# A state-space mixer and a gated FFN on one core: the first loads and dt products in another order, constant products ahead of and between them, the last group's vector work in another order, and one FFN weight split moved

## The chip, the core and the metric

The kernel runs on one core of one Trainium2 chip. The metric is the device time of one execution in microseconds (us). A core has five engines with queues of their own: PE (TensorE, matrix products; its weight loads are shown as PEld), DVE (VectorE), ACT (ScalarE), POOL (GpSimd) and SP (SyncE, which here only issues transfers). They meet through semaphores: an instruction waits until a counter has reached a number, and adds to another counter when it is done.

## The reference, cut to what matters

```python
zxbcdt = hidden_states @ in_proj_w.T              # 1024 tokens x 512, in_proj_w has 18560 rows
gate, xBC, dt = ...                               # 8192, 10240 and 128 columns
xBC = silu(causal_conv4(xBC) + conv_b)            # x 8192, B 8x128, C 8x128
dt = softplus(dt + dt_bias); A = -exp(A_log)
# per chunk of the sequence, per head: (C B^T * exp(segment sums of A dt)) @ (x dt), plus D x
y = y * silu(gate)
y = y * rsqrt(mean over a group of 1024 of y*y + 1e-5) * norm_w      # 8 groups
x1 = layernorm(x + y @ out_proj_w.T)
out = layernorm(x1 + ((x1 @ gate_w.T) * (x1 @ up_w.T)) @ down_w.T)   # 1376 wide, int weights times scales
```

## The kernel before

All 1024 tokens stay in SBUF with features on the partitions (`x_hi`, `x_lo`). Every large product is three passes of reduced-precision matmuls: each operand is split into a rounded part (`_hi`, rounded by ACT) and the rest (`_lo`, a subtraction on POOL or DVE), and hi x hi, hi x lo, lo x hi are added in one PSUM bank. A product of 128 weight rows with half the tokens (512) is four 128-row slices (c = 0 to 3) times three passes, 12 matmuls of 512 columns. PSUM has the pairs of banks `ip`, `yp`, `df` and `tr`.

The program goes through these stages, each engine with its own list written out by hand:

1. The start. SP loads the 128 dt rows of the weight, the tokens in four slices for the first half (q = 0) and four for the second (q = 1), and the first B and C rows (`bc_pack[0]`, 1024 weight columns and 10 convolution numbers a partition). ACT rounds each as it lands (L567, L572, L580), DVE takes the rests of the tokens (L909), POOL those of the weights (L442, L448). PE makes the dt product of q = 0 and then of q = 1 (L1384, both into `ip`), waits for `w_lo`, and goes through the four units of the first B/C block (`project`, L1357). ACT and DVE take dt on from `ip` (Abs on L587, its partner on L916, Exp and Ln on L590 and L592).
2. Seven more B/C blocks with the group scores (L1406), the scan of dt, and the first x and gate blocks.
3. Eight groups of eight blocks (k = 0 to 63). In a block PE makes the projections of the next block (L1357), the scan products (`scan`, L1470, from `m_sb` and `xs`) and the transposes. ACT makes decay factors (`decay`, L666, into two alternating `df` banks, each free again when DVE's `score`, L1023, has read it), DVE the convolution taps (L926), `score`, `x_times_dt` (L1000), `gate` (L993) and `y_skip` (L1030), and POOL multiplies by the gate (`gated`, L498), first half of the tokens, then second.
4. At a group's end comes a burst: the output projection of this group for eight token tiles t of 128 tokens (L1533). Tile t needs two chunks of 12 matmuls, c = 2t and 2t + 1. A chunk needs `yt_hi` (ACT, `y_hi`, L676) and `yt_lo` (DVE, `rest`, L1038) in one of two alternating buffers. The norm of a tile is Square (ACT, L726), a sum over blocks (DVE, `sum_squares`, L1092), a one-column matmul (`sum_rows`, L1505), `mean_squares` (DVE, L1097), a power on POOL (L488), and `accumulate` (DVE, L1106), which also frees the tile's `ip` bank. In the last group (`final=True`) the chunks go in the order 0, 2, 1, 3, 4, ..., no other group's work follows, and each tile is also layer-normed (`moments`, L1158 to L1162; POOL, L431; `normalize`, L1167) and for t = 0 to 3 transposed (`turn_normed`, L1498) and split (`turned_hi`, L771 and L773; `turned_lo`, L1173).
5. The FFN: blocks 0 and 1 by `project`, nine by a scheme of seven half products, then the down product and the last norm. `gu_hi` and `gu_lo` (L750, L1179) split an FFN weight block. PE's first FFN product waits for `gu_lo(0, 0)` through `f_lo`, and so does the load of block 2 (`load_gu`, L376); the third product waits for `gu_lo(1, 1)`.

The wait that decides where the Square of the first tile and `y_hi` may start is one number, for both halves of the tokens: `act.wait_ge(y_mul, g * (2 * GB) + (2 * (b0 + 4) + FIRST))`. POOL adds one to `y_mul` for each half of a block.

## Time and profile before

| | |
|---|---|
| median of 3 runs | 1631.29 us (1630.95 to 1631.6) |
| profiled execution, its own time | 1632.15 us |
| its span, first to last instruction | 1630.3 us |
| busy: PE, PEld, DVE, ACT, POOL | 1612.3, 1285.7, 1317.4, 1002.0, 543.6 us |
| granted PE clock, mean | 0.998 |

Times in a trace count from the span's start. A matmul's row shows its own time from start to end, and matmuls overlap: what the engine needs for one is the distance from one start to the next. "[0.69 <-DVE red L1092]" behind a row is the idle time of the engine before it and what ended that.

### The profile page before, as it was taken

Reading aid. Unit: us, or ns where it says so; the run is one execution under the profiler, and the core shown is the slowest. Engines: PE = TensorE matmul, PEld = TensorE weight load, DVE = VectorE, ACT = ScalarE, POOL = GpSimd, SP = SyncE. Lnnn points to the kernel's source line nnn. Section 1 sums busy time; section 2 is a strip of 40 time slices with the busy share of each in tenths; the row PEclk is TensorE's granted clock in tenths of the full one; section 3 lists DMA queues with packets and bytes.
Section 4 is the critical chain, followed back from the end, with each engine's and each line's share of the span. In section 5 each row is a group of like instructions: output and inputs, shape, how many; then the busy total and the mean of one; then the engine's idle time right before and its main releaser. Section 6 shows DMA issues by size and latency. Waiting matters only on the chain.

```text
span 1630.3 us, 36031 instructions
## 1 busy us (share of the span) xinstructions
PE 1612.3 (99%) x10794; PEld 1285.7 (79%) x10794; DVE 1317.4 (81%) x2034; ACT 1002.0 (61%) x2020; POOL 543.6 (33%) x482
## 2 busy tenths in 40 slices
PE   8999999999999999999999999999999999899998
PEld 6777778787878788778877887788778877687876
DVE  5878887788778877887788778877887798787765
ACT  6557775577557755775577557755775477545421
POOL 3364342244224422442144214321432143225410
PEclk9999999999999999999999999999999999999999
DMA  4247552255225522552255315531552165012201
GB/s 172 88 141 205 142 140 78 71 136 139 83 66 139 140 84 60 140 140 88 56 138 144 90 52 139 148 88 51 141 148 84 44 150 154 14 33 71 65 27 39
DMA packets 75699, 168.13 MB, mean 103 GB/s; under 512 B 15376, under 2 KB 18064, under 8 KB 75536
## 3 DMA queue, kind: packets, MB, share of 16 engines
q1 hardware_dynamic: 75520, 167.05, 37.0%
q10 hardware_dynamic: 144, 0.66, 0.1%
q8 instruction: 17, 0.28, 0.1%
q14 instruction: 18, 0.15, 0.0%
HBM read 157.70 MB, written 9.96 MB: 103 GB/s over the span
## 4 chain that ended last, share of the span: by engine, by line
PE 94%; DVE 3%; issue 1%; ACT 1%; DMA 0%; SPq 0%; POOL 0%; POOLq 0%; DVEq 0%; ACTq 0%
PE ip L1357 48%; PE ip L1533 21%; PE yp L1470 9%; PE tr L1450 3%; PE ip L1638 3%; PE yp L1357 2%; PE df L1575 2%; PE tr L1575 1%; PE yp L1575 1%; PE ip L1575 1%; DVE xc L926 1%; PE yp L1505 1%; DVE red L1092 0%; PE df L1406 0%; PE tr L1406 0%
## 5 line engine op out<-in xcount | busy, mean ns | idle before, releaser
L1357 PE MATMUL ip<-x_hi,w_hi 128*128 128x512 f32 x1120 | 455.4, 407 | 1.2 <-POOL w_lo L448 0.8
L1357 PE MATMUL ip<-x_lo,w_hi 128*128 128x512 f32 x1120 | 444.0, 396 | 0.0
L1357 PE MATMUL ip<-x_hi,w_lo 128*128 128x512 f32 x1120 | 443.4, 396 | 0.0
L666 ACT ACTIVATE df<-cum_i,neg_cum_j 128x256 f32<-128x256 f32 (+3 forms) x1024 | 354.2, 385 | 81.5 <-DVE m_sb L1023 75.8
L926 DVE SCALAR_TENSOR_TENSOR xc<-ip,prm,xc 128x510 f32<-128x510 f32 (+2 forms) x432 | 321.9, 746 | 66.6 <-ACT xc L598 56.1
L422 POOL TENSOR_TENSOR w_lo<-w_raw,w_hi 128x1024 fp32r<-128x1024 f32 x71 | 156.1, 2199 | 364.9 <-ACT w_hi L577 364.9
L1023 DVE SCALAR_TENSOR_TENSOR m_sb<-df,g_sb 128x320 f32<-128x320 f32 x512 | 242.5, 485 | 42.0 <-ACT df L666 32.0
L1357 PEld LDWEIGHTS ip<-x_hi,w_hi 128*128 128x128 f32 x1120 | 210.9, 188 | 58.5 <-issue 11.6
L1357 PEld LDWEIGHTS ip<-x_hi,w_lo 128*128 128x128 f32 x1120 | 210.9, 188 | 51.0
L1357 PEld LDWEIGHTS ip<-x_lo,w_hi 128*128 128x128 f32 x1120 | 211.2, 189 | 45.7
L498 POOL TENSOR_TENSOR work<-work 128x512 f32 (+1 forms) x128 | 162.8, 1294 | 176.0 <-DVE work L1030 175.8
L1533 PE MATMUL ip<-wo_hi,yt_hi 128*128 128x512 f32 x512 | 203.5, 405 | 3.2 <-DVE yt_lo L1038 3.2
L1533 PE MATMUL ip<-wo_lo,yt_hi 128*128 128x512 f32 x512 | 199.6, 398 | 0.0
L1533 PE MATMUL ip<-wo_hi,yt_lo 128*128 128x512 f32 x512 | 199.5, 397 | 0.0
L676 ACT CAST yt_hi<-work 128x512 fp32r<-128x512 f32 x128 | 79.3, 620 | 180.5 <-PE ip L1533 174.9
L598 ACT ACTIVATE xc<-ip,prm 128x512 f32<-128x512 f32 x144 | 112.0, 778 | 83.4 <-PE ip L1357 83.3
L1470 PE MATMUL yp<-m_sb,xs 64*64 64x256 f32 (+3 forms) x4096 | 154.9, 300 | 0.7 <-DVE m_sb L1023 0.7
L1470 PEld LDWEIGHTS yp<-m_sb,xs 64*64 64x64 f32 x4096 | 120.4, 133 | 42.9 <-issue 24.1
L1092 DVE TENSOR_REDUCE red<-sq 128x128 f32<-128x1024 f32 x64 | 127.9, 1998 | 12.0 <-ACT sq L726 12.0
L488 POOL TENSOR_TENSOR inv<-ms,neg_half 128x2 f32<-128x2 f32 (+1 forms) x36 | 35.0, 973 | 296.3 <-DVE ms L1097 296.3
L643 ACT ACTIVATE work<-ip 128x512 f32<-128x512 f32 x128 | 75.3, 588 | 72.9 <-PE ip L1357 72.7
L1533 PEld LDWEIGHTS ip<-wo_hi,yt_hi 128*128 128x128 f32 x512 | 96.2, 189 | 27.0 <-DVE yt_lo L1038 3.6
(225 smaller groups left out, 2241.5 us busy)
## 6 DMA issues: line engine op xcount, KB each, us to landing
cum_i<-cum_scratch SPq DMA_DIRECT2D x512, 160.0 KB, 3.1
w_raw<-in_pack SPq DMA_DIRECT2D x64, 514.5 KB, 4.2
wo_raw<-out_pack SPq DMA_DIRECT2D x64, 257.0 KB, 2.7
w_raw<-gu_pack SPq DMA_DIRECT2D x11, 512.0 KB, 3.7
g_sb<-g_scratch SPq DMA_DIRECT2D x8, 640.0 KB, 5.2
g_scratch<-work SPq DMA_DIRECT2D x7, 640.0 KB, 3.2
w_raw<-bc_pack SPq DMA_DIRECT2D x8, 517.0 KB, 4.2
wo_raw<-down_pack SPq DMA_DIRECT2D x11, 256.0 KB, 2.6
```

The costliest lines, as they stand in the source:

```text
L422: pool.tensor_tensor(r(w_lo[:, par, 0:cols]), w_raw[:, par, 0:cols], w_hi[:, par, 0:cols], ALU.subtract).then_inc(w_lo_done, 1)
L498: pool.tensor_tensor(y_sb[:, bass.ds(kk, 1), o], x_act[:, par, o].unsqueeze(1), g_act[:, par, o].unsqueeze(1), ALU.mult).then_inc(y_mul, 1)
L598: act.activation(xq(buf), bank.rearrange("p (b t) -> p b t", b=PAIR), ACT.Identity, bias=prm[:, par, col + 4:col + 5], scale=prm[:, par, c ...
L666: last = act.activation(df[:, u % 2, cols], cum_i[:, q, h, half, cols], ACT.Exp, bias=neg_cum_j[:, 4 * q + c, head])
L676: act.copy(r(yt_hi[:, pos % 2, :, :]), y_sb[:, b0:b0 + 4, t * P:(t + 1) * P]).then_inc(yhi_done, 1)
L926: dve.scalar_tensor_tensor(o[:, :, s:], i[:, :, :L - s], prm[:, par, col + 3 - s:col + 4 - s], o[:, :, s:], ALU.mult, ALU.add).then_inc(co ...
L1023: dve.scalar_tensor_tensor(m_sb[:, u, :], df[:, u % 2, 0:SC], 1.0, g_sb[:, b, :], ALU.min, ALU.mult).then_inc(m_done, 1)
L1092: dve.tensor_reduce(red[:, t % 2, :], sq[:, :, :].rearrange("p k t -> p t k"), AX.X, ALU.add).then_inc(red_done, 1)
L1357: last = pe.matmul(bank, r(w[:, par, at:at + P]), r(x), start=(n == 0), stop=(n == 3 * KC - 1))
L1470: last = pe.matmul(yp[h * HD:(h + 1) * HD, p, q * L + c * Q:(q + 1) * L], xs[rows, par, 4 * q + c, h * HD:(h + 1) * HD], m_sb[rows, 2 * b ...
L1533: last = pe.matmul(ip[:, t % 2, :], r(y[:, pos % 2, i, :]), r(w[:, b0 + i, :]), start=(c % 2 == 0 and (i, n) == (0, 0)), stop=(c % 2 == 1 ...
L1575: last = pe.matmul(fold_bank(n, to), r(a[:, c * P:(c + 1) * P]), r(b(c)), start=(start and i == 0), stop=(i == 5), skip_group_check=True)
```

## The change

At the start: SP loads the first B/C block in two pieces, columns 0 to 511 between the two halves of the tokens, the others and `dtp` behind them. ACT and POOL split it in two pieces. PE makes the first B/C unit between the dt product of q = 0 and that of q = 1. The dt products go to `df`, so that `ip` is free. PE issues four products of constants (4 x 256 outputs, 32-bit floats, into `tr`, read by nobody) ahead of everything, one behind the first matmul of the dt product and two behind the second. ACT makes Exp and Ln of dt after the first convolution tap.

In the last group: DVE makes both `gate`s of the last block behind all its scores, and `x_times_dt` one score earlier. PE's chunk 0 waits for one gate only. `y_hi` and `square` wait for POOL's first half alone where the tile lies in the first half. ACT squares tile 0 before the `y_hi` of chunk 3, and DVE takes `rest` of chunk 3 after `sum_squares(0)`. `sum_squares(1)`, `mean_squares(0)`, `rest(4)` and `rest(5)` stand ahead of the `moments` of tile 0. `gu_lo(0, 0)` goes from tile 2 to tile 6, and `gu_lo(1, 1)` from ahead of `normalize(7)` to behind `turned_lo(5)`.

```diff
                 if q == 0:
-                    sp.dma_start(dtp[:, :], dt_pack[:, HID:HID + 2]).then_inc(dtp_in, 16)
-            sp.dma_start(w_raw[:, 1, :], bc_pack[0]).then_inc(raw_in[1], 16)
+                    sp.dma_start(w_raw[:, 1, 0:HID], bc_pack[0][:, 0:HID]).then_inc(first_in, 16)
+            sp.dma_start(w_raw[:, 1, HID:1034], bc_pack[0][:, HID:1034]).then_inc(raw_in[1], 16)
+            sp.dma_start(dtp[:, :], dt_pack[:, HID:HID + 2]).then_inc(dtp_in, 16)
...
+                if q == 0:
+                    act.wait_ge(first_in, 16)
+                    act.copy(r(w_hi[:, 1, 0:HID]), w_raw[:, 1, 0:HID]).then_inc(first_hi, 1)
...
-                act.wait_ge(y_mul, g * (2 * GB) + (2 * (b0 + 4) + FIRST))
+                act.wait_ge(y_mul, g * (2 * GB) + (2 * (b0 + 4) + FIRST - (1 if t < TT // 2 else 0)))
...
                     y_hi(g, 1, pos=2)
+                    square(g, 0)
                     y_hi(g, 3, pos=3)
-                    square(g, 0)
...
-                    gate(k + 1, 0, nxt)
+                    if not early:
+                        gate(k + 1, 0, nxt)
                     if not last:
                         score(k + 1, 0, 1)
+                        if early:
+                            x_times_dt(k + 1, 0, nxt)
                         score(k + 1, 1, 0)
                         if early:
-                            x_times_dt(k + 1, 0, nxt)
+                            x_times_dt(k + 1, 1, nxt)
                         score(k + 1, 1, 1)
-                        if early:
-                            x_times_dt(k + 1, 1, nxt)
                         score(k + 1, 2, 0)
                     if early:
                         score(k + 1, 2, 1)
                         score(k + 1, 3, 0)
                         score(k + 1, 3, 1)
+                        gate(k + 1, 0, nxt)
                     gate(k + 1, 1, nxt)
...
                 sum_squares(0)
+                if final:
+                    rest(g, 3)
                 for t in range(TT):
                     if final:
-                        if 0 < t < TT - 1:
...
+                        if t == 0:
+                            sum_squares(1)
+                            mean_squares(0, 1)
+                            rest(g, 4)
+                            accumulate(0)
+                            rest(g, 5)
...
-                        if t == 2:
+                        if t == TT - 2:
                             gu_lo(0, 0)
...
-            gu_lo(1, 1)
             normalize(TT - 1)
             turned_lo(TT // 2)
             turned_lo(TT // 2 + 1)
+            gu_lo(1, 1)
...
+            pe.sem_inc(ip_done, 2)
+            pe.wait_ge(pool_const, 2)
+            for _ in range(4):
+                pe.matmul(tr[0:4, 0, 0:L], ones[:, :], scan_ones, start=True, stop=True)
...
+                        for _ in range((1, 2, 0, 0)[c] if q == 0 and i == 0 else 0):
+                            pe.matmul(tr[0:4, 0, 0:L], ones[:, :], scan_ones, start=True, stop=True)
-                last.then_inc(ip_done, 1)
-            pe.wait_ge(w_lo_done, 2)
...
+                last.then_inc(dt_mm, 1)
+                if q == 0:
+                    pe.wait_ge(first_hi, 1)
+                    for i, (w, x) in enumerate(((w_hi, x_hi), (w_hi, x_lo), (w_lo, x_hi))):
+                        if i == 2:
+                            pe.wait_ge(first_lo, 1)
+                        for c in range(KC):
+                            last = pe.matmul(bc_bank(0), r(w[:, 1, c * P:(c + 1) * P]), r(x[:, c, 0:HALF]),
+                                             start=(i == 0 and c == 0), stop=(i == 2 and c == KC - 1))
+                    last.then_inc(ip_done, 1)
+            for j in range(1, 4):
+                if j == 2:
+                    pe.wait_ge(w_lo_done, 2)
                 project(1, j // 2, j % 2, bc_bank(j)).then_inc(ip_done, 1)
...
-                        pe.wait_ge(ip_free, read if final else read - 1)
+                        pe.wait_ge(ip_free, read - 1)
                         pe.wait_ge(yhi_done, g * (2 * TT) + 1)
-                    elif c == 2 and not final:
+                    elif c == 2:
                         pe.wait_ge(ip_free, read)
```

What stands on PE at the start of the program. Before, the dt product of q = 0, that of q = 1 and then the first B/C unit:

```order
L1384 MATMUL ip<-x_hi,w_hi 128x512 x4
L1384 MATMUL ip<-x_hi,w_lo 128x512 x4
L1384 MATMUL ip<-x_lo,w_hi 128x512 x4
L1384 MATMUL ip<-x_hi,w_hi 128x512 x4
L1384 MATMUL ip<-x_hi,w_lo 128x512 x4
L1384 MATMUL ip<-x_lo,w_hi 128x512 x4
L1357 MATMUL ip<-x_hi,w_hi 128x512
```

Now, at the same place (`tr<-sq,ones` is a constant product, `df<-` the dt product, `ip<-` the first B/C unit):

```order
L1368 MATMUL tr<-sq,ones 4x256 x4
L1407 MATMUL df<-x_hi,w_hi 128x512
L1410 MATMUL tr<-sq,ones 4x256
L1407 MATMUL df<-x_hi,w_hi 128x512
L1410 MATMUL tr<-sq,ones 4x256 x2
L1407 MATMUL df<-x_hi,w_hi 128x512 x2
L1407 MATMUL df<-x_hi,w_lo 128x512 x4
L1407 MATMUL df<-x_lo,w_hi 128x512 x4
L1418 MATMUL ip<-x_hi,w_hi 128x512 x4
L1418 MATMUL ip<-x_lo,w_hi 128x512 x4
L1418 MATMUL ip<-x_hi,w_lo 128x512 x4
L1407 MATMUL df<-x_hi,w_hi 128x512 x4
```

The first B/C unit has moved ahead of the second dt product, and seven constant products stand ahead of and inside the first.

What stands on DVE from the last block's two `y_skip`s (L1030) into the last burst, before:

```order
L1030 SCALAR_TENSOR_TENSOR work<-work,wo_raw,yp 128x8x64 x2
L1038 TENSOR_TENSOR yt_lo<-work,yt_hi 128x512 x2
L1092 TENSOR_REDUCE red<-sq 128x128
L1097 TENSOR_SCALAR ms<-yp 128x1
L1092 TENSOR_REDUCE red<-sq 128x128
L1106 SCALAR_TENSOR_TENSOR acc<-ip,inv,acc 128x512
L1158 BN_STATS stats<-acc 128x6
L1160 BN_AGGR mv<-stats 128x2
L1162 TENSOR_SCALAR var<-mv 128x1
L1038 TENSOR_TENSOR yt_lo<-work,yt_hi 128x512
L1097 TENSOR_SCALAR ms<-yp 128x1
L1038 TENSOR_TENSOR yt_lo<-work,yt_hi 128x512
```

Now, from the same `y_skip`s (L1039), where L1047 is `rest`, L1102 `sum_squares`, L1107 `mean_squares` and L1116 `accumulate`:

```order
L1039 SCALAR_TENSOR_TENSOR work<-work,wo_raw,yp 128x8x64 x2
L1047 TENSOR_TENSOR yt_lo<-work,yt_hi 128x512
L1102 TENSOR_REDUCE red<-sq 128x128
L1047 TENSOR_TENSOR yt_lo<-work,yt_hi 128x512
L1102 TENSOR_REDUCE red<-sq 128x128
L1107 TENSOR_SCALAR ms<-yp 128x1
L1047 TENSOR_TENSOR yt_lo<-work,yt_hi 128x512
L1116 SCALAR_TENSOR_TENSOR acc<-ip,inv,acc 128x512
L1047 TENSOR_TENSOR yt_lo<-work,yt_hi 128x512
L1177 BN_STATS stats<-acc 128x6
L1179 BN_AGGR mv<-stats 128x2
L1181 TENSOR_SCALAR var<-mv 128x1
```

The first reduction now has one `rest` ahead of it, and four `rest`s stand ahead of the first layer-norm statistics where there were two.

## Rows read from the trace of the kernel before

**Rows 1.** The page's first line: span and instructions.
```profile
span 1630.3 us, 36031 instructions
```
**Rows 2.** Waits of PE, whole span: total, times, longest, in us.
```profile
PE ip L1384 <- ACT x_hi L572: 5.4, 2, 4.9
PE ip L1533 <- DVE yt_lo L1038: 3.2, 3, 2.0
```
**Rows 3.** Timeline, 0 to 16 us: start, duration, engine, line, operation [idle before].
```profile
0.77 0.31 POOL L415 MEMSET sq<- 128x256 f32 x1
...
4.90 0.80 PE L1384 MATMUL ip<-x_hi,w_hi 128*128 128x512 f32 x1 [4.90 <-ACT x_hi L572]
...
6.15 2.48 PE L1384 MATMUL ip<-x_hi,w_hi 128*128 128x512 f32 x3 [0.45 <-ACT x_hi L572]
...
8.43 1.91 PE L1384 MATMUL ip<-x_hi,w_lo 128*128 128x512 f32 x4
...
10.48 0.62 ACT L572 CAST x_hi<-acc 128x512 fp32r<-128x512 f32 x1 [0.65 <-DMA acc<-hid_t]
...
11.31 1.10 PE L1384 MATMUL ip<-x_hi,w_hi 128*128 128x512 f32 x4
...
11.85 1.05 ACT L580 CAST w_hi<-w_raw 128x1024 fp32r<-128x1024 f32 x1 [0.76 <-DMA w_raw<-bc_pack]
...
12.98 2.01 POOL L448 TENSOR_TENSOR w_lo<-w_raw,w_hi 128x1024 fp32r<-128x1024 f32 x1 [7.41 <-ACT w_hi L580]
```
**Rows 4.** Chain that ended last, in order of time: start, duration, what.
```profile
15.04 5.89 PE ip L1357 x24
20.93 5.62 PE yp L1357 x24
...
34.99 1.24 PE df L1406 x16
```
**Rows 5.** The chain in the last burst.
```profile
1409.35 7.43 PE ip L1533 x24
...
1424.61 5.88 PE ip L1533 x24
```
**Rows 6.** Timeline of PE in the last burst.
```profile
1393.55 0.77 PE L1470 MATMUL yp<-m_sb,xs 64*64 64x192 f32 x16 [0.68 <-DVE m_sb L1023]
...
1403.84 0.38 PE L1505 MATMUL yp<-ones,red 128*128 128x1 f32 x2 [0.69 <-DVE red L1092]
...
1417.15 0.48 PE L1533 MATMUL ip<-wo_hi,yt_hi 128*128 128x512 f32 x1
...
1424.61 0.50 PE L1533 MATMUL ip<-wo_hi,yt_hi 128*128 128x512 f32 x1 [0.98 <-DVE yt_lo L1038]
```
**Rows 7.** Timelines of POOL, ACT and DVE in the last burst.
```profile
1396.03 2.53 POOL L498 TENSOR_TENSOR work<-work 128x512 f32<-128x512 f32 x2
...
1400.23 0.62 ACT L676 CAST yt_hi<-work 128x512 fp32r<-128x512 f32 x1 [1.01 <-PE ip L1533]
...
1401.84 1.95 DVE L1092 TENSOR_REDUCE red<-sq 128x128 f32<-128x1024 f32 x1 [0.26 <-ACT sq L726]
...
1407.60 0.69 DVE L1158 BATCH_NORM_STATS2 stats<-acc 128x6 f32<-128x512 f32 x1
...
1408.62 0.68 DVE L1038 TENSOR_TENSOR yt_lo<-work,yt_hi 128x512 fp32r<-128x512 f32 x1
```
**Rows 8.** Busy time in one later tile: us, then each engine with its instructions.
```profile
1430.86:1437.19 6.33, 6.33 (x34) 5.14 (x32) 5.88 (x10) 3.31 (x6) 1.10 (x2) 1.00 0.00 1
```
**Rows 9.** Timelines of DVE and PE where the FFN begins.
```profile
1452.01 1.22 DVE L1179 TENSOR_TENSOR w_lo<-w_raw,w_hi 128x1024 fp32r<-128x1024 int32 x1
...
1454.55 1.28 DVE L1173 TENSOR_TENSOR x_lo<-tr,x_hi 128x512 fp32r<-128x512 f32 x2
...
1456.88 0.48 PE L1357 MATMUL ip<-x_hi,w_hi 128*128 128x512 f32 x1
```

**Rows 10.** The page's transfers: count, KB each, median us from issue to landing.
```profile
w_raw<-gu_pack SPq DMA_DIRECT2D x11, 512.0 KB, 3.7
```

More of the change, by code:

```diff
@@ L579, in _ @@
             act.wait_ge(raw_in[1], 16)
-            act.copy(r(w_hi[:, 1, :]), w_raw[:, 1, 0:1024]).then_inc(w_hi_done, 1)
+            act.copy(r(w_hi[:, 1, HID:1024]), w_raw[:, 1, HID:1024]).then_inc(w_hi_done, 1)
             act.wait_ge(dtp_in, 16)
@@ L585, in _ @@
             for q in range(2):
-                act.wait_ge(ip_done, q + 1)
-                act.activation(dt_e[:, q * HALF:(q + 1) * HALF], ip[:, q, :], ACT.Abs,
+                act.wait_ge(dt_mm, q + 1)
+                act.activation(dt_e[:, q * HALF:(q + 1) * HALF], df[:, q, :], ACT.Abs,
                                bias=dtp[:, 0:1]).then_inc(dt_act, 1)
-            act.wait_ge(dt_act, 3)
-            act.activation(dt_e[:, :], dt_e[:, :], ACT.Exp, scale=-1.0).then_inc(dt_act, 1)
-            act.wait_ge(dt_act, 4)
-            act.activation(dt_l[:, :], dt_e[:, :], ACT.Ln, bias=ones[:, 0:1]).then_inc(dt_act, 1)
             def tap0(seq, c, bank, buf, col, par):
@@ L632, in _ @@
             tap0(2, 0, bc_bank(0), 0, 0, 1)
+            act.wait_ge(dt_act, 3)
+            act.activation(dt_e[:, :], dt_e[:, :], ACT.Exp, scale=-1.0).then_inc(dt_act, 1)
+            act.wait_ge(dt_act, 4)
+            act.activation(dt_l[:, :], dt_e[:, :], ACT.Ln, bias=ones[:, 0:1]).then_inc(dt_act, 1)
             conv_bc(1, 1)
@@ L1085, in one @@
                     rest(g, 1, pos=2)
-                    rest(g, 3, pos=3)
             def burst(g, final=False):
@@ L1109, in burst @@
                 sum_squares(0)
+                if final:
+                    rest(g, 3)
                 for t in range(TT):
                     if final:
-                        if 0 < t < TT - 1:
-                            rest(g, 2 * t + 2)
-                        mean_squares(t, 1)
-                        if 0 < t < TT - 1:
-                            rest(g, 2 * t + 3)
-                        if t + 1 < TT:
-                            sum_squares(t + 1)
-                        accumulate(t)
-                        if t == 2:
+                        if t == 0:
[4 more added lines that the diff above has]
+                            rest(g, 5)
+                        else:
+                            if 1 < t < TT - 1:
+                                rest(g, 2 * t + 2)
+                            mean_squares(t, 1)
+                            if 1 < t < TT - 1:
+                                rest(g, 2 * t + 3)
+                            if t + 1 < TT:
+                                sum_squares(t + 1)
+                            accumulate(t)
+                        if t == TT - 2:
                             gu_lo(0, 0)
@@ L1383, in _ @@
                             pe.wait_ge(x_lo_done, q * KC + c + 1)
-                        last = pe.matmul(ip[:, q, :], r(w[:, 0, c * P:(c + 1) * P]), r(x[:, c, q * HALF:(q + 1) * HALF]),
+                        last = pe.matmul(df[:, q, :], r(w[:, 0, c * P:(c + 1) * P]), r(x[:, c, q * HALF:(q + 1) * HALF]),
                                          start=(i == 0 and c == 0), stop=(i == 2 and c == KC - 1))
-                last.then_inc(ip_done, 1)
-            pe.wait_ge(w_lo_done, 2)
-            for j in range(4):
-                if j < 2:
-                    pe.wait_ge(ip_free, j + 1)
+                        for _ in range((1, 2, 0, 0)[c] if q == 0 and i == 0 else 0):
[13 more added lines that the diff above has]
+                    pe.wait_ge(w_lo_done, 2)
                 project(1, j // 2, j % 2, bc_bank(j)).then_inc(ip_done, 1)
```

15 lines of the change are left out of this document (10 added, 5 removed).

## The prediction

> **What bounds the kernel now.** I read the page first, then the waits of PE, then the timelines of the two places where PE waits. PE is the bound: of the span of 1630.3 us [rows 1] its busy time, 1612.3 in the table above, leaves 18. Nearly all of that lies in two places. At the start PE stands still until 4.90 us and once more behind the first matmul, 5.4 us in two waits; in the last burst it waits 3.2 us for `yt_lo` [rows 2]. Everything between follows PE's own pace, so what the change does to the 1370 us of blocks between them costs and gives nothing: the looser waits on `y_mul` there release engines on which PE does not wait.
>
> The reader is to see two more losses that are no waits. Four 512-column matmuls take 1.91 us from 8.43 but 1.10 us from 11.31 [rows 3], and later 24 take 5.62 us, 0.234 each [rows 4]: until some time between 8.43 and 11.31 PE ran at the lower of its two clock levels (1.2 GHz), with 0.43 us from start to start instead of 0.23. The same happens in the last burst behind the 2.0 us wait: 24 matmuls take 7.43 us there and 5.88 us fifteen microseconds on [rows 5], 1.55 us more.
>
> **The start.** The end of this stage is the start of the second B/C unit. Before, the two dt products and the first unit are done at 15.04 + 5.89/2 = 17.99 us [rows 4]; of this 15.04 is set by the transfer of the whole first B/C block, its rounding (11.85, 1.05 us) and its rest on POOL (12.98, 2.01 us) [rows 3].
>
> Now the same 36 matmuls stand in another order. The fourth token slice is unchanged: its matmul started one slow distance ahead of 8.43, at 8.0 [rows 3]. With PE at the full clock from there, that one and the eight behind it take 9 x 0.234 = 2.1, to 10.1; the first B/C unit 2.8, to 12.9; the dt product of q = 1 2.8, to 15.7. That is 2.3 us sooner. Is each operand there? The first weight half is one 256 KB load placed ahead of the q = 1 tokens. What such a load costs is bounded by 11.85 against 10.48: the block of twice that size landed 1.37 us behind the last tokens [rows 3], so 0.7 us. It lands near 8.1, is rounded by 8.7 (0.62 us as a 512-column cast) and has its rest by 10 (half of 2.01, up to 1.3); the rest is wanted at 10.1 + 8 x 0.234 = 12.0, 2 us later. The last q = 1 tokens were rounded at 11.1, now at 11.8; wanted at 12.9. The second weight half lands as before, its rest is there by 13.8, and the third unit wants it at 18.5. If this cover were gone, each microsecond late would be one lost. Exp and Ln, moved behind the first tap, are hidden by the three B/C units that PE still has in front of it, and `dtp` is wanted only by the same dt chain: nothing.
>
> **The constant products.** The trace has none of this shape. The nearest are the group scores, 32-bit floats: eight matmuls (16 records), 1280 columns, in 1.24 us at the full clock [rows 4]. If each pair runs side by side, 640 columns pass one after another, 1.94 ns a column and 0.50 us for 256; if not, 0.25. If it ran as the other matmuls do, half of 0.234, 0.12. At the lower clock these double. I take 0.50 and 1.0, as the number format is that of the scores. The Trainium skill (FP8 and Floating Point Precision, TensorE Precision Notes) says that true FP32 goes through the array in four passes; by it 256 columns are an estimated 0.43 us at 2.4 GHz and 0.85 at 1.2, and the start would give 2.2 us instead of the 2.1 below. The first four can start when POOL's fill of `sq` ends at 1.1 [rows 3] and last to 5.1 at the most, 0.2 behind the 4.90 of before. PE is then busy from 1.1. Before, the clock rose 3.5 to 6.4 us behind the first matmul [rows 3]; the same from 1.1 gives 4.6 to 7.5. I take 7: first dt matmul 5.1, one constant to 6.5, the second dt matmul to 6.9 (its tokens allowed 6.15), two constants to 8.0, then the third, and the fourth at 8.2 instead of 8.0. So the start gives 2.3 - 0.2 = **2.1 us**.
>
> **The last burst.** I follow PE, DVE, ACT and POOL from the last scan. PE waits 0.68 us for the last score [rows 6]. A `gate`, an operation like the `rest` of 0.68 us [rows 7], stood between the first two scores, and behind it two ACT decays for each `df` bank; behind all scores it releases that chain, of which ACT's decays keep part: 0.4 us. Chunk 0 starts at 1394.3 - 0.4 = 1393.9, and needs only the gate that is done by 1393.7. Chunks take 2.92 each (1394.3 to 1400.2, where ACT was released by the second [rows 7]): three end at 1402.7.
>
> POOL's two halves take 2.53 us from 1396.03 [rows 7]; ACT now waits for the first half only, 1397.0 with 0.3 of the shift. `y_hi` and Square take 1.6 together (1400.23 to 1401.84 [rows 7]) and the first reduction 1.95: 1400.6. Its column sum is wanted at 1402.7, so the 0.69 us wait at 1403.84 [rows 6] goes. Then `rest(3)` beside the next Square (1.0), reduction to 1403.7, mean, `rest(4)` to 1404.4, POOL's power beside it, `accumulate(0)` to 1405.2; chunk 3 ends at 1405.8. So chunk 4 need not wait either: the 2.0 us wait and the 1.55 us of lower clock [rows 2, 5] go.
>
> The stall is not all gone. `rest(5)` needs a buffer that chunk 3 frees, and ends at 1407.1. Behind it on DVE: `moments` (1407.60 to 1408.62, 1.0 [rows 7]), mean 0.1, reduction 1.95, accumulate 0.65, normalize 0.45, `moments` 1.0, and only then `rest(6)` 0.65: 1412.9. PE ends chunks 4 and 5 at 1405.9 + 5.9, and with sums and transposes would start chunk 6 at 1412.15. So a new wait of 0.8 us, with chunk 6 at 1413.0 against 1417.15 [rows 6]: 4.15 us.
>
> From chunk 6 to chunk 8 before took 7.46 us (1417.15 to 1424.61, with a wait of 0.98 [rows 6]); DVE had `gu_lo(0, 0)` there, the 1.22 us operation of [rows 9]. Without it a tile takes 6.3, DVE busy 5.88 [rows 8]: 1.15 us. Later tiles had that pace before. The burst gives 4.15 + 1.15 = **5.3 us**.
>
> **The FFN splits.** `gu_lo(0, 0)` now makes DVE's tile 6 about 7.0 us instead of 5.9, so tile 7's normalization comes about 1 later; its chain has slack. `gu_lo(1, 1)` moves behind the two `turned_lo`s, which ended at 1455.75: 1.15 more is 1456.9, and PE wants it at 1456.88 [rows 9]. I charge 0.1, between 0 and 1.
>
> **Sum.** 2.1 + 5.3 - 0.1 = 7.3 us. The span becomes 1623.0; the profiled execution, 1632.15 before, 1624.85. It stands 0.86 above the median of the runs, which becomes 1631.29 - 7.3 = **1624.0**.
>
> **The rivals.** (A) The clock does not rise sooner: the constant products, only four weight columns wide, could count for little. Then at 1.0 each they delay the third token slice to 9.0 and the fourth to 9.4, the clock rises near 10.9 as before, and the B/C unit ends near 17.8: the start gives 0.2, the total 5.4, 1625.9. For it: after 4.90 PE worked with small gaps, and the lower clock still lasted beyond 8.43 [rows 3]. Against: the full clock came once those gaps had ended, and now PE has almost none from 1.1 on. The Trainium skill (TensorE: Matmul & The Clock Gate, What's actually happening) has a throttled default that activity releases, and says the number of slow matmuls varies from run to run; that fits the two episodes here and would spread the runs between my case and this. Chance 0.2.
>
> (B) The burst keeps a long wait: DVE has little slack, and if the new wait before chunk 6 is over 2 us instead of 0.8, the clock falls again, as it did behind the 2.0 us wait and not behind 0.98. Price 1.2 + 1.55: total 4.6, 1626.7. Against: the chain to `rest(6)` has only terms with rows. Chance 0.12.
>
> (C) The handover to the FFN costs 1 us: 1625.0. Chance 0.06.
>
> (D) Slower. `gu_lo(0, 0)` also releases the load of FFN block 2, now issued some 21 us later in the burst, and ACT's conversion of that block stands ahead of `turned_hi(4)`. In the old times: issue 1448.1, landing 3.7 later [rows 10], conversion 1.05, at 1452.9, when ACT is first wanted at about 1453. Each further microsecond stops ACT, then PE. It takes a landing of 11 us to eat the 7.3; 7 us would cost 3 and a fall of the clock. Chance 0.02. That the change does nothing, since another wait closes both gaps, I give 0.02.
>
> **Chances and range.** My own case has 0.58, with 1623.2 to 1624.8 (0.2 us at the start by the clock, 0.8 of burst wait gone or doubled). Cases A to C reach to 1626.7; I take 1622.7 to 1626.4. A measurement of this kernel can tell about 0.2%, 3.3 us, from no change: faster 0.94, same 0.04, slower 0.02.
>
> **What would show it.** The second B/C unit starts at 15.7 to 16.0, the matmuls behind the fourth token slice are 0.23 apart; PE's wait for `w_lo` is gone; in the burst one wait for `yt_lo` of 0.8 ahead of chunk 6 and none ahead of chunks 3, 4 and 8; no 24 matmuls over 7 us; the third FFN product waits under 0.3. Matmuls 0.43 apart behind 8.2 would show A, a second long wait B, an idle ACT ahead of `turned_hi(4)` D. The prediction is wrong if the gap moves to a place where I saw slack, the dt chain or the first B/C taps above all.

## The result and the profile after

The changed kernel takes 1627.29 us in the median of 15 runs (1626.86 to 1628.45), the kernel before 1631.79 beside it (1630.22 to 1633.23): ratio 0.9974, 95% interval 0.9966 to 0.9982. That is 4.5 us less where 7.3 were forecast, and 0.9 above the range. The profiled execution has a span of 1626.0 us against 1630.3 [rows 1].

In PE's waits (total, times, longest) the two long ones of [rows 2] are gone, and new ones stand among them:

```profile
PE tr L1368 <- POOL neg_half L417: 1.7, 1, 1.7
PE ip L1380 <- DVE xc L935: 1.1, 1, 1.1
PE ip L1566 <- DVE yt_lo L1047: 0.7, 2, 0.4
PE ip L1380 <- issue: 0.7, 1, 0.7
PE df L1407 <- ACT x_hi L577: 0.7, 2, 0.5
PE tr L1483 <- DVE work L996: 0.6, 1, 0.6
```

The reader is to see the 1.1 us for `xc`, which no wait of before answers to. To find where time came and went I cut both traces at five places that are the same work in both, and read one start at each. For all kernels of this study:

| kernel | second B/C unit starts | from there to ACT's `wo_hi` of block 56 | from there to the first chunk of the last burst | to the transpose of tile 6 | to the first fold product | span |
|---|---|---|---|---|---|---|
| before | 17.96 | 1278.01 | 98.28 | 58.16 | 25.86 | 1630.3 |
| changed | 16.05 | 1279.00 | 99.10 | 52.98 | 26.84 | 1626.0 |
| r1_changed (the same again) | 16.49 | 1278.54 | 99.28 | 53.00 | 26.86 | 1626.2 |
| e1_start | 15.62 | 1278.76 | 98.01 | 58.19 | 25.84 | 1628.4 |
| e2_last | 17.68 | 1278.40 | 99.85 | 53.74 | 25.84 | 1627.6 |
| e3_noconst | 18.60 | 1278.09 | 99.44 | 52.98 | 26.83 | 1627.9 |
| e4_gu11 | 16.03 | 1278.77 | 99.41 | 53.00 | 26.97 | 1626.2 |
| e5_short | 15.78 | 1278.29 | 97.91 | 53.28 | 26.81 | 1624.1 |
| r2_short (e5_short again) | 16.39 | 1278.15 | 97.91 | 53.28 | 26.93 | 1624.7 |
| e6_pad | 18.09 | 1278.10 | 99.79 | 58.17 | 25.86 | 1632.1 |
| e7_pad20 | 16.55 | 1278.60 | 98.62 | 52.97 | 27.08 | 1625.8 |
| e8_best | 15.88 | 1277.96 | 97.95 | 54.41 | 25.86 | 1624.0 |
| e9_gu2 | 16.55 | 1277.88 | 97.92 | 54.04 | 25.85 | 1624.2 |
| e10_gu3 | 16.61 | 1277.95 | 97.91 | 54.11 | 25.84 | 1624.4 |

Each row is one execution. The three kernels with the old start show how far a column moves without an edit in its stretch: 17.68 to 18.09 at the second B/C unit. From the first fold product (a product of the FFN's nine blocks) to the end it is 151.9 to 152.1 us in every kernel. The changed kernel against before: the start gives 1.91, the stretch behind it takes 0.99 back, the stretch before the burst 0.82, the burst gives 5.18, the handover to the FFN takes 0.98. Together 4.30, the difference of the spans.

**The start**, where [rows 3] had the slow matmuls (start, duration, engine, line, operation):

```profile
1.68 3.21 PE L1368 MATMUL tr<-sq,ones 128*4 128x256 f32 x8 [1.68 <-POOL neg_half L417]
5.12 0.50 PE L1407 MATMUL df<-x_hi,w_hi 128*128 128x512 f32 x1 [0.23 <-ACT x_hi L577]
...
8.55 1.10 PE L1407 MATMUL df<-x_hi,w_lo 128*128 128x512 f32 x4
...
16.05 0.39 PE L1380 MATMUL ip<-x_hi,w_hi 128*128 128x512 f32 x1
```

Four matmuls take 1.10 us from 8.55, where the first four behind the fourth slice took 1.91: full clock. The first weight halves come in time, and nothing waits for `w_lo`.

**Behind it, the scan of dt.** Up to the scan itself the whole gain is there: DVE begins it at 110.36 us, before at 112.27. Then come SP's rows (issue start, duration):

```profile
110.40 3.19 SPq L330 DMA_DIRECT2D cum_scratch<-red  x4
113.63 2.17 SPq L332 DMA_DIRECT2D wo_raw<-out_pack  x1
115.85 8.01 SPq L338 DMA_DIRECT2D cum_scratch<-work  x8
127.50 3.63 SPq L323 DMA_DIRECT2D cum_i<-cum_scratch  x8
```

and ACT's, where the first decay waits for the last of these transfers:

```profile
133.31 1.28 ACT L674 ACT_TABLE_LOAD   x1 [2.08 <-DMA cum_i<-cum_scratch]
134.61 1.35 ACT L674 ACTIVATE df<-cum_i,neg_cum_j 128x256 f32<-128x256 f32 x4
```

Before, the last of SP's rows and the first of ACT's were:

```profile
129.12 3.63 SPq L322 DMA_DIRECT2D cum_i<-cum_scratch  x8
```

```profile
134.17 1.28 ACT L666 ACT_TABLE_LOAD   x1 [1.04 <-DMA cum_i<-cum_scratch]
```

The gain shrinks from 1.91 at the scan to 1.62 at SP's first `cum_i` load and 0.86 at the table load: 0.3 is lost in SP's issues and 0.76 between the last issue and its landing. PE's work now runs up against this chain. Its rows:

```profile
137.90 1.10 PE L1483 MATMUL tr<-ident,work 128*128 128x128 f32 x8 [0.62 <-DVE work L996]
139.70 0.49 PE L1380 MATMUL ip<-x_hi,w_hi 128*128 128x512 f32 x1 [0.71 <-issue]
```

and before:

```profile
140.61 0.49 PE L1357 MATMUL ip<-x_hi,w_hi 128*128 128x512 f32 x1 [0.40 <-issue]
```

That product starts 5.09 us behind the first decay now and 5.14 before (the first decay stood at 135.47), so PE follows ACT here, and the 0.9 us that are left at this place are left at block 56 too.

**Block 57**, ACT and then DVE and PE:

```profile
1302.65 1.34 ACT L674 ACTIVATE df<-cum_i,neg_cum_j 128x256 f32<-128x256 f32 x4
1307.14 0.71 ACT L674 ACTIVATE df<-cum_i,neg_cum_j 128x192 f32<-128x192 f32 x2 [3.15 <-issue]
```

```profile
1307.88 0.49 DVE L1032 SCALAR_TENSOR_TENSOR m_sb<-df,g_sb 128x320 f32<-128x320 f32 x1 [2.42 <-ACT df L674]
```

```profile
1310.95 0.50 PE L1380 MATMUL ip<-x_hi,w_hi 128*128 128x512 f32 x1 [1.09 <-DVE xc L935]
```

ACT has four of six decays done and stands still for 3.15 us with nothing to wait for. The score, the taps and PE follow late. Before, ACT stood still 1.33 us a few instructions further, ahead of the scaling of `wo_raw`, which nobody wanted soon:

```profile
1303.56 2.07 ACT L666 ACTIVATE df<-cum_i,neg_cum_j 128x256 f32<-128x256 f32 x6
...
1308.70 0.72 ACT L695 ACTIVATE wo_raw<-wo_raw 128x512 f32<-128x512 f32 x1 [1.33 <-issue]
```

**The burst**: PE's first two waits in it:

```profile
1406.19 0.47 PE L1566 MATMUL ip<-wo_hi,yt_hi 128*128 128x512 f32 x1 [0.20 <-DVE acc L1116]
1413.07 0.50 PE L1566 MATMUL ip<-wo_hi,yt_hi 128*128 128x512 f32 x1 [0.41 <-DVE yt_lo L1047]
```

where before it had

```profile
1409.35 0.51 PE L1533 MATMUL ip<-wo_hi,yt_hi 128*128 128x512 f32 x1 [2.01 <-DVE yt_lo L1038]
```

The granted clock is full through the whole burst now; before it stood at the lower level from 1410.1 to 1413.6 us.

**The handover**: POOL and DVE, against [rows 9]:

```profile
1450.02 0.74 POOL L538 TENSOR_TENSOR work<-work,w_raw 128x256 f32<-128x256 f32 x1
1450.83 1.59 POOL L540 TENSOR_TENSOR work<-w_raw,work 128x256 f32<-128x256 f32 x1
```

```profile
1450.58 1.26 DVE L1198 TENSOR_TENSOR w_lo<-w_raw,w_hi 128x1024 fp32r<-128x1024 int32 x1
```

```profile
1452.46 1.05 ACT L839 CAST w_sums<-work 128x1024 fp32r<-128x1024 f32 x1 [2.15 <-POOL work L540]
```

POOL's last sum takes 1.59 us beside DVE's split, where it took 0.73 before:

```profile
1456.00 0.73 POOL L535 TENSOR_TENSOR work<-w_raw,work 128x256 f32<-128x256 f32 x1
```

ACT waits for it, and `turned_hi(6)` stands behind it on ACT. So it is in this execution; the experiments show that the price does not hang on this one row.

### The profile page after: what moved, and what is told of

It reads as the page before. It is cut to its first block, busy times and chain, and to the rows that moved or that the text cites. A ratio compares the mean times of both kernels' runs of the same rounds, so it can differ in the third digit from the quotient of the medians.

```text
span 1626.0 us, 36141 instructions
## 1 busy us (share of the span) xinstructions
PE 1612.7 (99%) x10808; PEld 1284.8 (79%) x10808; DVE 1317.4 (81%) x2034; ACT 1000.6 (62%) x2021; POOL 544.2 (33%) x483
## 4 chain that ended last, share of the span: by engine, by line
PE 89%; DVE 4%; POOL 1%; issue 1%; ACT 1%; SPq 1%; DMA 1%; DVEq 0%; ACTq 0%; POOLq 0%
PE ip L1380 44%; PE ip L1566 21%; PE yp L1503 9%; PE ip L1671 3%; PE tr L1483 3%; PE yp L1380 2%; PE df L1608 2%; PE tr L1608 1%; PE yp L1608 1%; PE ip L1608 1%; DVE xc L935 1%; PE yp L1538 1%; DVE red L1102 1%; DVE m_sb L1032 0%; SPq L338 0%
## 5 line engine op out<-in xcount | busy, mean ns | idle before, releaser
L1102 DVE TENSOR_REDUCE red<-sq 128x128 f32<-128x1024 f32 x64 | 127.8, 1998 | 9.3 <-ACT sq L735 9.3
L1566 PEld LDWEIGHTS ip<-wo_hi,yt_lo 128*128 128x128 f32 x512 | 96.5, 188 | 23.5
```

The costliest lines, as they stand in the source:

```text
L1102: dve.tensor_reduce(red[:, t % 2, :], sq[:, :, :].rearrange("p k t -> p t k"), AX.X, ALU.add).then_inc(red_done, 1)
L1566: last = pe.matmul(ip[:, t % 2, :], r(y[:, pos % 2, i, :]), r(w[:, b0 + i, :]), start=(c % 2 == 0 and (i, n) == (0, 0)), stop=(c % 2 == 1 ...
```

## The experiments

### One half of the change at a time, and the constants

e1_start is the kernel before with every edit of the start and none of the rest. 

> The kernel before with the start edits alone (first loads, order of the first products, dt products in df, Exp and Ln later, seven constant products). Theory: the start itself gives 1.9 us at the second B/C unit, as in the changed kernel (16.05 against 17.99), and 1.0 of it is lost at the first decay of block 0, which waits for cum_i behind SP's chain of cum_scratch stores and loads (134.61 against 135.47, 0.9 left). If ACT's idle time of 3.1 us in block 57, which stands where the instructions are issued and not behind a semaphore, belongs to where ACT's code lies (the start edits move it), it comes here too and PE is 0.3 us later than before from 1312 on: span 1630.0 to 1630.6. Rival 1, the 3.1 us is chance of one execution: span 1629.4, ratio 0.9995. Rival 2, the whole start gain reaches the end: span 1628.4, ratio 0.9988.

Measured: 1630.23 us beside 1631.76, ratio 0.999 (0.9981 to 0.9999), span 1628.4. The span fits rival 2, but not because the whole gain of the start came through: here the start gives 2.34, the stretch behind it takes 0.75 back, and 0.27 comes at the burst's start, 1.9 in all. So the loss behind the scan is there, a little smaller than I had it. The part on ACT fell: its stall is 0.9 us, at the `wo_raw` scaling:

```profile
1306.58 0.72 ACT L703 ACTIVATE wo_raw<-wo_raw 128x512 f32<-128x512 f32 x1 [0.89 <-issue]
```

So the long stall comes with the other half of the change. That half alone is e2_last. 

> The kernel before with the last group's order alone, both FFN weight splits left where they were. Theory: the burst gives what the changed kernel shows there less what gu_lo(0, 0) costs in tile 2: chunk 6 starts 4.3 us sooner than 1417.15 and chunk 8 3.2 to 4.3 sooner, the rest of the 5.3 comes only with the moved split; the handover to the FFN loses nothing, so the span is 1626.0 to 1627.1, ratio 0.9975 with 1.0 of split cost counted. Rival: gu_lo(0, 0) cost nothing of its own once the stall is gone, and the handover keeps it all: 5.3, span 1625.0, ratio 0.9968. ACT's idle time without a semaphore in block 57 should be the 1.3 us of before, since ACT's code ahead of it hardly moves; if it is 3.1 there, its size does not hang on the start edits.

Measured: 1628.95 beside 1631.76, ratio 0.9982 (0.9973 to 0.9991), span 1627.6. The span lies 0.5 above my range. The stall is the longest of all, against my guess that this half would leave it alone, and the column of the burst's start reads 99.85:

```profile
1308.91 0.71 ACT L666 ACTIVATE df<-cum_i,neg_cum_j 128x192 f32<-128x192 f32 x2 [3.90 <-issue]
```

The table prices the splits: unmoved, the burst takes 53.74 instead of 52.98 and the handover 25.84 instead of 26.84. Moving them gives 0.76 and costs 1.00 (against the changed kernel).

e3_noconst takes the seven constant products out of the changed kernel. 

> The changed kernel without its seven constant products. Theory: without them PE is idle until 4.90 and the clock rises near 10 as before, so that the first dt product loses what it won: the second B/C unit starts at 17.4 to 17.9 instead of 16.05. The first decay then comes at 135.5 instead of 134.6, and the span is 0.9 us longer, 1626.9, ratio to before 0.9979. Rival 1: the clock rises as early without them, since PE's first matmul still stands at 4.90 and the later order alone gives the gain: 16.05 and an unchanged span of 1626.0. Rival 2: the loss at the start is 1.8 and all of it reaches the end, 1627.8.

```diff
-            pe.wait_ge(pool_const, 2)
-            for _ in range(4):
-                pe.matmul(tr[0:4, 0, 0:L], ones[:, :], scan_ones, start=True, stop=True)
...
-                        for _ in range((1, 2, 0, 0)[c] if q == 0 and i == 0 else 0):
-                            pe.matmul(tr[0:4, 0, 0:L], ones[:, :], scan_ones, start=True, stop=True)
```

Measured: 1628.85 beside 1631.76, ratio 0.9981 (0.9972 to 0.999), span 1627.9. PE's start:

```profile
8.82 1.91 PE L1404 MATMUL df<-x_hi,w_lo 128*128 128x512 f32 x4
10.53 1.91 PE L1404 MATMUL df<-x_lo,w_hi 128*128 128x512 f32 x4
12.23 1.85 PE L1413 MATMUL ip<-x_hi,w_hi 128*128 128x512 f32 x4
13.92 1.08 PE L1413 MATMUL ip<-x_lo,w_hi 128*128 128x512 f32 x4
...
18.60 0.39 PE L1377 MATMUL ip<-x_hi,w_hi 128*128 128x512 f32 x1
```

Behind the fourth token slice twelve matmuls run at the lower clock, and the second B/C unit starts at 18.60, later even than before and than my 17.4 to 17.9. The whole gain of the start hangs on the constants: 2.0 to 3.0 us against the 15.62 to 16.61 of the nine other runs with them and the changed kernel. Of the 2.55 us against the changed kernel 1.9 reach the span, near rival 2 (1627.8) and not the 0.9 that I expected, as the stretch behind the start is 0.9 shorter with a late start (1278.09).

### Is it the place in ACT's code?

In the built program ACT's instructions can be numbered, waits and register steps included, the first as 0. The change adds one at the start and ten in the group loop, run in every group: eight for the wait on `y_mul` ahead of Square, and two register steps for the looser wait ahead of `y_hi`, whose number now differs between tiles. With those numbers the stalled instruction is 575 in before (the scaling) and in e2_last (the fifth decay), 576 in e1_start (the scaling) and in the changed kernel, e3_noconst and e4_gu11 (the fifth decay). e5_short gives the group loop its old code back. 

> The changed kernel, with ACT's looser y_mul waits and the new wait ahead of Square in the last group alone; the group loop's code is that of before again, 10 instructions shorter than in the changed kernel. Theory: in all kernels so far with the 10 extra instructions ACT stands still 3.1 to 3.9 us in block 57 without a semaphore, and in the two without them 0.9 and 1.3, always at the 575th or 576th instruction of its program: the code behind that place is not there when ACT first comes to it. With the short loop the place falls on the wo_raw scaling again: 0.9 to 1.3 us, PE waits for no xc in block 57, and the span is 1.2 us shorter than the changed kernel's, 1624.8; the start and the burst unchanged. Rival: the long stall belongs to the last group's edits themselves (their waits), or to the load of the queues, and stays over 3 us: span 1626.

```diff
-                act.wait_ge(y_mul, g * (2 * GB) + (2 * (b0 + 4) + FIRST - (1 if t < TT // 2 else 0)))
+                act.wait_ge(y_mul, g * (2 * GB) + (2 * (b0 + 4) + FIRST - (1 if isinstance(g, int) and t < TT // 2 else 0)))
...
             def square(g, t):
                 act.wait_ge(red_done, g * TT + (t + 1))
-                act.wait_ge(y_mul, (g + 1) * (2 * GB) + (FIRST - (1 if t < TT // 2 else 0)))
+                if isinstance(g, int):
+                    act.wait_ge(y_mul, (g + 1) * (2 * GB) + (FIRST - (1 if t < TT // 2 else 0)))
```

Measured: 1626.05 beside 1631.37, ratio 0.9965 (0.9951 to 0.9978), span 1624.1. The stall went where the theory had it:

```profile
1306.52 0.72 ACT L703 ACTIVATE wo_raw<-wo_raw 128x512 f32<-128x512 f32 x1 [1.05 <-issue]
```

and the table's column has 97.91 us instead of 99.10. The span is 0.7 below my 1624.8, since the stretch behind the start was 0.71 shorter than in the changed kernel's execution, without an edit there. The reverse is e6_pad, which adds only that wait to the kernel before. 

> The kernel before with nothing but the new wait on y_mul ahead of each Square, which never has to wait there in the group loop; it makes ACT's code 8 instructions longer ahead of the last group's loop, and no work changes place. Theory: the 575th instruction is now the last decay of the last scores of block 57 or the register step behind it instead of the wo_raw scaling, it is reached 1 to 2 us sooner, and the stall is 2 to 3 us; PE then waits for xc in block 57 and the span is 0.3 to 1.2 us longer than before, ratio 1.0002 to 1.0007 (at the edge of what the runs tell; the trace decides). Rival: code length has nothing to do with it, stall 1.3, span 1630.3.

```diff
                 act.wait_ge(red_done, g * TT + (t + 1))
+                act.wait_ge(y_mul, (g + 1) * (2 * GB) + (FIRST - (1 if t < TT // 2 else 0)))
                 act.activation(sq[:, :, :], y_sb[:, :, t * P:(t + 1) * P], ACT.Square).then_inc(sq_done, 1)
```

Measured: 1633.91 beside 1631.37, ratio 1.001 (1.0001 to 1.002), span 1632.1. Eight waits that never wait make the kernel slower, by an interval that just leaves out 1:

```profile
1303.80 1.79 ACT L666 ACTIVATE df<-cum_i,neg_cum_j 128x256 f32<-128x256 f32 x5
1308.93 0.37 ACT L666 ACTIVATE df<-cum_i,neg_cum_j 128x128 f32<-128x128 f32 x1 [3.33 <-issue]
```

Five decays run, the sixth stalls, and it is number 575 again. I had its place right and its price too low: PE lost 1.5 (99.79 against 98.28) and the span 1.8, where I gave 0.3 to 1.2. e7_pad20 pushes the place further forward. 

> The kernel of e5_short with 20 increments of a semaphore that nobody waits for at the end of ACT's burst in the group loop, so that ACT's code ahead of the last group's loop is 20 instructions longer. Each costs ACT well under 0.1 us where it has slack of 1 us and more. Theory: the stall stays at the 575th or 576th instruction, which is now the third pair of decays of block 57, reached near 1300.8 instead of 1307. In all six kernels the stall ended 12.1 to 12.8 us behind the wo_hi cast of block 56, however early it began; if that holds, it lasts 5 to 7 us here and PE loses 3 to 5 us, span 1628 to 1630. If the fetch begins when ACT comes to the place, it lasts 3 to 4 us, PE loses 1 to 2. Rival: no dependence on the place in the code, a stall of 1 to 1.3 and the span of e5_short.

```diff
+                if not final:
+                    for _ in range(20):
+                        act.sem_inc(pad, 1)
```

Measured: 1627.19 beside 1631.37, ratio 0.9973 (0.9962 to 0.9983), span 1625.8.

```profile
1283.12 1.36 ACT L675 ACTIVATE df<-cum_i,neg_cum_j 128x256 f32<-128x256 f32 x4 [1.26 <-issue]
...
1305.05 2.09 ACT L675 ACTIVATE df<-cum_i,neg_cum_j 128x256 f32<-128x256 f32 x6 [2.20 <-issue]
```

The second of these is the stall. It is now ahead of the first of the six decays, number 576: the place holds a third time, though I had looked for it 2 us sooner. Its length fits neither of my two guesses. It ends 9.9 us behind the `wo_hi` of block 56 instead of 12.1 to 12.8, so there is no fixed arrival, and it lasts 2.2 us, not 3 to 4. The 1.26 us at the end of the burst before are no second stall: ACT stands still there in every group of this kernel, 1.62 to 1.65 us in the other six where the kernel before has 0.27 to 0.29, so 1.35 us are the twenty increments themselves, 0.07 each.

```profile
1119.57 1.36 ACT L675 ACTIVATE df<-cum_i,neg_cum_j 128x256 f32<-128x256 f32 x4 [1.62 <-issue]
```

The changed kernel and the short loop were then run once more, on one chip. 

> The changed kernel once more, beside e5_short's kernel on the same chip. Theory: ACT stands still 3 to 4 us at the fifth decay of the last six in block 57 in this execution too, from block 56's wo_hi cast to the burst's first chunk PE takes 99.1 to 99.9 us, and the median is 1.0 to 1.5 us above that of the kernel with the short loop. Rival: the long stall was an accident of the executions looked at; then 97.9 here.

> e5_short's kernel once more, beside the changed kernel. Theory: stall of 0.9 to 1.3 us at the wo_raw scaling, 97.9 us from block 56's wo_hi cast to the burst's first chunk, median 1625.8 to 1626.3. Rival: equal medians within 0.3 us.

Measured: 1627.44 against 1626.38 us (ratios to before 0.9973, 0.9962 to 0.9984, and 0.9966, 0.9952 to 0.9979; single runs overlap slightly, 1626.52 to 1627.99 and 1625.37 to 1626.74). The stalls are 3.33 and 1.31 us, at the same two instructions, and the column reads 99.28 and 97.91. It is not an accident of one execution.

### The handover, and a kernel with all of it

e4_gu11 puts only `gu_lo(1, 1)` back ahead of the last normalize. 

> The changed kernel with gu_lo(1, 1) back ahead of the last normalize (gu_lo(0, 0) stays in tile 6). Theory: of the 5.3 us that the burst gives, 1.0 is lost behind the third FFN product: gu_lo(1, 1) ends 0.3 late for PE, and beside it POOL's last operation of weight_sums takes 1.59 us instead of 0.73, which makes ACT's w_sums cast, turned_hi(6) and PE later. With the split back in front, weight_sums takes 0.7 to 0.9, the third FFN product starts 5.3 us sooner than before (1451.6) and the span is 1.0 us shorter, 1625.0. Rival: POOL's std_inv then takes 1.5 instead of 0.55 beside the split, as in the kernel before, normalize comes a microsecond later, and since the burst now ends with less slack the gain is 0 to 0.3: 1625.7 to 1626.0. Second rival: DVE is so late at that place that PE's third product waits, and the span is longer by 0.5.

Measured: 1627.18 beside 1631.76, ratio 0.9973 (0.9963 to 0.9984), span 1626.2. The rival holds in kind: the handover stays at 26.97. With `gu_lo(0, 0)` in tile 6 POOL's last layer-norm power starts 1.1 us later, counted from the transpose of tile 6 (0.78 to 0.80 behind it, otherwise 0.31 or 0.32 ahead of it, in the kernels with it in an earlier tile), and one of three collisions follows. In e4_gu11 the power runs beside the other split and takes 1.54 us instead of 0.55. In the changed kernel the last sum runs beside it. In e5_short, with the same order as the changed kernel, the sum begins first and the split is the one that lasts longer; PE waits for it, and the handover is 26.81 all the same:

```profile
1448.96 0.73 POOL L540 TENSOR_TENSOR work<-w_raw,work 128x256 f32<-128x256 f32 x1
```

```profile
1449.06 1.72 DVE L1199 TENSOR_TENSOR w_lo<-w_raw,w_hi 128x1024 fp32r<-128x1024 int32 x1
```

```profile
1450.83 0.50 PE L1381 MATMUL ip<-x_hi,w_hi 128*128 128x512 f32 x1 [0.85 <-DVE w_lo L1199]
```

So the price belongs to the split in tile 6 and not to one of these rows. So e8_best, on top of e5_short, puts `gu_lo(0, 0)` in tile 4, `gu_lo(1, 1)` back, and SP's load behind the stores. 

> The kernel of e5_short with three more edits: gu_lo(0, 0) in tile 4 instead of 6, gu_lo(1, 1) back ahead of the last normalize, and SP's load of the first out_pack block behind the stores of cum_scratch instead of ahead of them. Expected by place: the stores begin 0.6 us sooner, at the end of DVE's copies, and the first decay of block 0 comes 0.6 sooner (PE gets at most the 1.3 us that it waits between 137 and 140); in the burst DVE takes gu_lo(0, 0) in a tile with slack: 0.3 to 0.8 us of the burst lost; the handover from the transpose of tile 6 to the first fold takes 25.84 us again, as with both splits where they were, instead of 26.84. Net 0.8 to 1.3 us less than e5_short: span 1623.5 to 1624.0, ratio 0.9961. Rival: std_inv beside gu_lo(1, 1) is late again because gu_lo(0, 0) still delays tile 7, and the handover stays at 26.9: span 1624.6.

```diff
-            sp.dma_start(wo_raw[:, 0, :], out_pack[0]).then_inc(wo_in[0], 16)
             sp.wait_ge(dt_dve, 11)
...
+            sp.dma_start(wo_raw[:, 0, :], out_pack[0]).then_inc(wo_in[0], 16)
             sp.wait_ge(cum_stored, 16 * 3 * NCH)
```

Measured: 1625.85 beside 1631.37, ratio 0.9964 (0.995 to 0.9978), span 1624.0: no gain over e5_short that can be told. Two parts came, one did not. The load's move works: the distance from the second B/C unit to block 56 is 1277.96 (1277.88 and 1277.95 in the next two), as short as before, where it was 1278.15 to 1279.00 with an early start and the load in the old place. The handover is 25.86 again. But the burst takes 54.41 for it, 1.1 more than in e5_short and 1.4 more than in the changed kernel, with one wait of 1.14 us ahead of chunk 12:

```profile
PE ip L1567 <- DVE yt_lo L1048: 1.5, 2, 1.1
```

The last two kernels move `gu_lo(0, 0)` alone, to tile 2 and to tile 3. 

> The kernel of e8_best with gu_lo(0, 0) back in tile 2, so that both FFN splits stand where they stood before the change. Expected from the kernel that had the last group's order with both splits unmoved: from the first chunk of the burst to the transpose of tile 6 53.7 us (54.4 with the split in tile 4, 53.0 to 53.3 in tile 6), and 25.86 from there to the first fold (25.86 with it in tile 4, 26.8 in tile 6): 79.6 in all against 80.3 of e8_best and 80.1 of e5_short. Span 0.7 us under e8_best: 1623.3, ratio 0.996. Rival: the split costs the same 54.4 here, since DVE's slack is used up by then: span 1624.0.

> The kernel of e8_best with gu_lo(0, 0) in tile 3. The cost of the split in the burst lies between those of tile 2 (0.7 us more than without it there) and tile 4 (1.1 to 1.4), and the handover takes 25.86: span 1623.5 to 1624.0. If the price hangs on which half of the tile's order DVE is late in, and not on how far the burst has come, it is the 53.7 of tile 2 again.

Measured: 1626.08 and 1625.97 beside 1631.7, ratios 0.9965 (0.9952 to 0.9979) and 0.9964 (0.9951 to 0.9978), spans 1624.2 and 1624.4. The burst takes 54.04 and 54.11, the handover 25.85 and 25.84. I had 53.7 for tile 2 and both spans lower, 1623.3 and 1623.5 to 1624.0. Burst and handover together are 79.89 and 79.95, against 80.09 in e5_short and 79.82 in the changed kernel: wherever that 1.2 us operation stands, the two stretches together cost about the same. The four kernels with the short loop are not to be told apart by their times, and their medians lie 1.2 to 1.4 us under the changed kernel's 1627.29, which ran beside other runs; on one chip the difference was 1.06.

## Why the prediction missed

**The step that failed** is in its first part: "Everything between follows PE's own pace, so what the change does to the 1370 us of blocks between them costs and gives nothing". 1.8 us are lost there. In the spans 3.0 us of the 7.3 are missing: 1.2 at block 57 and 1.0 in the dt chain, both under this sentence, 0.9 at the FFN splits, 0.2 at the start, less 0.25 that the burst gave beyond its forecast. I had read PE's waits and none of the other engines' idle times that end in "issue", and I priced the waits on `y_mul` by what they wait for, not as instructions that lengthen a loop.

- **Block 57**: 1.2 us (99.10 against 97.91), not in my sum. Shown by e5_short, e6_pad and the repeated pair. Kernels with ten or eight more instructions in ACT's group loop stall 3.1 to 3.9 us inside a chain that PE waits for (with twenty 2.2), those without stall 0.9 to 1.3 ahead of a scaling that nobody waits for. 0.3 of the 1.2 comes back in the burst (52.98 against 53.28, and 53.00 against 53.28 in the repeated pair), so the loop is worth 0.9, near the 1.06 between the medians.
- **The dt chain**: 0.99 in this execution, 0.5 in the repeated one. I had written that its Exp and Ln are hidden, which holds (the scan starts 1.91 us sooner), and named the dt chain as where slack might be missing. The missing slack was further down, in SP's issues and the landings of `cum_i`, and how late these land differs between executions of one kernel (2.18 and 1.68 us behind the last issue), for a reason that stays open; the load of `wo_raw` in the middle of it was the part that could move (e8_best to e10_gu3).
- **The FFN splits**: 0.98, I had charged 0.1. "Its chain has slack" was wrong for the last layer norm. This is rival C's price, which had a chance of 0.06. The 0.76 that the burst gets for it leaves a net loss of 0.2. Rival D's path was touched too, though not at its price: ACT's conversion of FFN block 2 ends 0.21 us before ACT is wanted in the changed kernel (1447.56 against 1447.77), but in five of the seven executions with the split in tile 6 it came late and held ACT back, by 0.2 us (r1_changed) to 0.8 (e7_pad20). The conversion starts 3.6 to 4.6 us behind the issue of its load, where I had 3.7, and not the 7 and more of rival D.
- **The start**: 1.91 (1.47 in the repeat) for 2.1. The mechanism is shown by e3_noconst; rival A is out. Without the constants I had the second unit at 17.8, it is at 18.60. Two terms were off and offset each other, which is luck: the constants began at 1.68 us, behind POOL's fill of `neg_half`, and not at 1.1, and one took 0.85 us at the lower clock and not 1.0. In other executions with the constants the second unit starts as early as 15.62 and as late as 16.61.
- **The burst**: 0.37 us at its start for 0.4 (98.28 against 97.91; but e1_start, with the old order of the last group, has 98.01, so the moved gates may be worth only 0.1, though the wait for the last score shrank from 0.68 to 0.39), a wait of 0.41 ahead of chunk 6 for 0.8, chunk 6 to 8 in 6.24 us instead of 7.46, so 1.22 for 1.15, and no second long wait, so rival B is out. In all 5.55 (0.37 of e5_short and 5.18 of the changed kernel) for 5.3; in e5_short alone 5.25.

The two terms worked out row by row came within 0.3 in the profiled execution; the loss was in what I had not opened.

## What to carry to other kernels

A wait that is always met still costs a place in the instruction stream: where the control code differs only for one group, keep the extra instructions out of the loop that all groups share, and look in the trace for idle time that ends in "issue" on every engine, once before and once after. When a gain moves work earlier, follow the next chain that isn't PE's own (here SP's issues and a round trip through memory) and see whether it moves along. An operation moved out of a busy stretch has to be priced where it lands too: this one, with what followed it, cost as much in tile 6 as in tile 2.

## What the runs showed of the hardware

**Code that is reached for the first time.** In all twelve kernels ACT stops in block 57, the first pass through the second half of the last group's loop, at its instruction 575 or 576, whatever stands there, for 0.9 to 3.9 us. The page of the changed kernel lists queues for instructions beside those for data (packets, MB, share):

```profile
q8 instruction: 17, 0.28, 0.1%
q14 instruction: 18, 0.15, 0.0%
```

The first comes to 16.5 KB a packet, the second to 8.3; whose instructions a queue carries is not shown. The Trainium skill (Advanced Engine Details and Errata, ISA Cache) gives an engine's instruction cache 32 KB in only two lines of 16 KB, 256 instructions each. The fixed place and the first queue's packets agree with that; that the stop is the load of the next line is my inference, as the trace doesn't time these packets. What starts the load, and so how long the stop is, stays open: 0.9 to 1.3 us where ACT comes to the place late, 3.1 to 3.9 where it comes 1.9 to 2.5 us sooner, so that in all these the stop ends 12.1 to 12.8 us behind the `wo_hi` of block 56; but 2.2 in e7_pad20, where it comes sooner still and the stop ends at 9.9.

**DVE and POOL beside each other.** POOL's sum of 256 columns takes 1.59 us beside DVE's split in the changed kernel and 0.73 to 0.74 alone; it began 0.25 behind the split and ended 0.58 behind the split's end. In e5_short it began 0.10 ahead of the split and took 0.73, and the split took 1.72 instead of 1.22. The Trainium skill (SBUF — State Buffer, SBUF: two separate sides) says that the two share a port pair under an exclusive lock, so that the second one blocks for the whole instruction. The rows agree with that: the one that begins second is the one that lasts longer.

**Constant products.** The trace records the clock that PE is granted, at the lower level (1.2 GHz) or at the full one (2.4 GHz). In the ten executions with the seven constant products the full level comes between 4.3 and 7.5 us (4.39 in the changed kernel); in the four without them between 10.7 and 13.9 (10.67 before, 12.40 in e2_last, 12.03 in e6_pad, 13.89 in e3_noconst). PE was at work from 1.7 us on in the first and from 4.8 to 5.1 in the others. So products of four weight columns, read by nobody, bring the full clock forward. One costs 0.5 us at the full clock (1.03 for two), as the 32-bit scores of [rows 4] suggested, and 0.81 to 0.86 at the lower (starts at 1.68, 2.49, 3.34 and 4.20), where the prediction took 1.0. The 3.21 us of the four include a piece at the full clock. When within its range the clock rises differs from one execution to the next, and with it the second B/C unit, 15.62 to 16.61.
